# Attention's weight folding and first five pipeline steps moved into the tail of the stage before it, setup merged into the first stage, rows of x, out and the expert results in 4 KB pieces

## What was changed

It has four parts.

1. `setup` is gone as a block. Its loads and small operations are now in `gnn0`: of x, only graphs 0 to 3 are asked for ahead of the first adjacency load, and the other seven pieces, the shared weights, the routes and the biases follow between the loads of the first graphs. VectorE does its small operations behind its work in steps 1 to 6 of `gnn0`, and adding the shared weights to the routed ones moves from lag 0 to lag 1 on GpSimd.
2. `gnn1` and `gnn1_weights` are now a class whose bodies can be called from another block. The last seven steps of `ffn0` (its drain) get a tail: the first two do the weight folding on TensorE and VectorE, the other five do steps 0 to 4 of `gnn1`. The GpSimd and SyncE work of these steps follows their own work of `ffn0`. `gnn1`'s own block begins with step 5. The two copies of the pick patterns that ScalarE made are now GpSimd's.
3. To have room for both stages at once, the attention's large buffers (L, E, ET) share the memory of `ffn0`'s weight table WC, `residual` is a ring of 4 graphs in place of one for all 32, `f` is a ring of 4 in place of 2, and GpSimd fills `residual` at lag 4 in place of 1. `ffn0` takes its PSUM banks from those that `gnn1` uses from step 5 on.
4. x is handed over as (128, 64, 128), out comes back so, and the row numbers that the scatter targets are partition * 64 + tile in place of tile * 128 + partition. A piece of 8 tiles on one partition is then contiguous in DRAM, 4 KB.

```diff
-def gnn0(nc, outer, X, x_rest_in, ident, ..., weights_in, ...):
+def gnn0(nc, outer, X, ident, mhalf, lneps, rmseps, epsi, WC, WS, biases, ids, gnn0_weights, ffn0_weights, ffn0_weights_in, d):
...
+        def load_x(eng, k):
+            eng.dma_start(xs[:, 8 * k:8 * k + 8, :], d["x"][:, 8 * k:8 * k + 8, :]).then_inc(x_in[min(k, 2)], 16)
             @block.sync
             def _(sp):
-                load_ffn0(sp, ffn0_weights, ffn0_weights_in, d)
+                load_x(sp, 0)
+                sp.dma_start(eps[:, :], d["a_eps"].partition_broadcast(P)).then_inc(eps_in, 16)
...
+                        if isinstance(pair(g), int):
+                            if number(g) == 0:
+                                sp.dma_start(WS[:, :, :], d["WsT"]).then_inc(shared_in, 16)
+                            if number(g) == 1:
+                                sp.dma_start(idi[:, :], d["route"]).then_inc(small_in, 16)
+                                sp.dma_start(bs[:, :], d["bsT"]).then_inc(small_in, 16)
+                                sp.dma_start(biases[:, 0:EXPERTS0, :], d["brT"]).then_inc(small_in, 16)
+                            if number(g) < 7:
+                                load_x(sp, number(g) + 1)
+                            else:
+                                load_ffn0(sp, ffn0_weights, ffn0_weights_in, d)
...
+                    if (g := at(0)) and isinstance(pair(g), int) and number(g):
+                        first_steps(number(g) - 1)
...
             def _(pe):
-                pe.wait_ge(weights_in, 16 * 5)
+                pe.wait_ge(ident_ready, 2)
                 def body(at):
+                    if (g := at(2)) and isinstance(pair(g), int) and number(g) == 0:
+                        pe.wait_ge(weights_in, 16 * 5)
...
+HEAD_STEPS = 5
+HEAD_TAIL = 2
 def ffn0(...)
...
-                load_gnn1(sp, gnn1_raw, gnn1_raw_in, d)
+                following.load(sp)
+                ahead = following.sync(sp)
+                for i in range(HEAD_STEPS):
+                    ahead(peeled4(i))
...
-                sweep(dve, 7, body)
+                prepare, ahead = following.prepare_vector(dve), following.vector(dve)
+                def tail(k):
+                    if k < HEAD_TAIL:
+                        prepare(k)
+                    else:
+                        ahead(peeled4(k - HEAD_TAIL))
+                sweep(dve, 7, body, tail=tail)
...
                 sweep(pool, 0, body)
+                following.prepare_gpsimd(pool)
+                ahead = following.gpsimd(pool)
+                for i in range(HEAD_STEPS):
+                    ahead(peeled4(i))
...
-                sweep(act, 5, body)
+                sweep(act, 7, body, tail=tail)         # tail: ahead(peeled4(k - HEAD_TAIL)) for k >= HEAD_TAIL
-                sweep(pe, 6, body)
+                sweep(pe, 7, body, tail=tail)          # tail: prepare(k), then ahead(peeled4(k - HEAD_TAIL))
...
+        self.L, self.E = [cut(0), cut(1)], [cut(2), cut(3)]     # of big, the memory of WC
...
-                    if g := at(1):
+                    if g := at(4):
+                        if isinstance(pair(g), int) and number(g) == 0:
+                            pool.wait_ge(self.made, MADE)
-                        pool.wait_ge(normed, count(g, 2))
+                        pool.wait_ge(self.normed, count(g, 2))
+                        pool.wait_ge(self.weighted, count(g, 16, HEADS + 1, back=4))
...
-                sweep4(pe, 7, body)
+                    sweep4(pe, 7, self.tensor(pe), start=HEAD_STEPS)      # and so on each engine
...
-                    made(pool.iota(target[...], [[NODES, GRAPHS], [P, TILES]], base=k * TOKENS, channel_multiplier=1))
+                    made(pool.iota(target[...], [[TILES, GRAPHS], [1, TILES]], base=k * TOKENS, channel_multiplier=GRAPHS * TILES))
...
-        yt = rows_out[0:CHOICES * TOKENS, :].rearrange("(k j v t p) d -> k j v p t d", k=CHOICES, v=2, t=UNIT, p=P)
-        ot = out.rearrange("g n d -> (g n) d").rearrange("(j v t p) d -> j v p t d", v=2, t=UNIT, p=P)
+        yt = rows_out[0:CHOICES * TOKENS, :].rearrange("(k p j v t) d -> k j v p t d", k=CHOICES, v=2, t=UNIT, p=P)
+        ot = out.rearrange("p (j v t) d -> j v p t d", v=2, t=UNIT)
```

More of the change, by code:

```diff
@@ L49, in loads, with sweep @@
     return 16 * (pair(g) - back) + 16
-def sweep(eng, depth, body, units=GRAPHS):
+def sweep(eng, depth, body, units=GRAPHS, tail=None):
     first = (depth + 3) // 2 * 2
@@ L66, in sweep, with peeled4, sweep4 @@
         body(peeled(i))
-def sweep4(eng, depth, body, units=GRAPHS):
+        if tail:
+            tail(i - units)
+def peeled4(i, units=GRAPHS):
+    return lambda lag: (*graph(i - lag), (i - lag) % 4, (i - lag) // 4) if 0 <= i - lag < units else None
+def sweep4(eng, depth, body, units=GRAPHS, start=0):
     first = (depth + 7) // 4 * 4
-    def peeled(i):
-        return lambda lag: (*graph(i - lag), (i - lag) % 4, (i - lag) // 4) if 0 <= i - lag < units else None
-    for i in range(first):
+    peeled = peeled4
+    for i in range(start, first):
         body(peeled(i))
@@ L170, in gnn0 @@
         p_out = bank("a_pout")
+        x_in = [sem(f"a_x_in{k}") for k in range(3)]
+        eps_in, shared_in, small_in = (sem(n) for n in ("a_eps_in", "a_shared_in", "a_small_in"))
+        weights_in = sem("a_weights_in")
+        ident_ready = sem("a_ident")
+        loops_ready = sem("a_loops_ready")
+        shared_ready = sem("a_shared_ready")
+        table = sem("a_table")
         rms_weight = sem("a_rms_weight")
@@ L472, in body, with tail @@
                                                                   bias=biases[:, bass.ds(e, 1), 2 * l + k]).then_inc(relu[l + 1], 1)
-                sweep(act, 5, body)
+                ahead = following.scalar(act)
+                def tail(k):
+                    if k >= HEAD_TAIL:
+                        ahead(peeled4(k - HEAD_TAIL))
+                sweep(act, 7, body, tail=tail)
             @block.tensor
@@ L512, in body, with tail @@
                         mm.then_inc(product, 1)
-                sweep(pe, 6, body)
+                prepare, ahead = following.prepare_tensor(pe), following.tensor(pe)
+                def tail(k):
+                    if k < HEAD_TAIL:
+                        prepare(k)
+                    else:
+                        ahead(peeled4(k - HEAD_TAIL))
+                sweep(pe, 7, body, tail=tail)
 HEADS = 8
@@ L569, in gnn1 @@
[L569 to L601, removed]
@@ L919, in gnn1_weights @@
-def gnn1_weights(nc, outer, values_w, qk_all, qk_c, out_c, minus, part1, part2, queriesT, head_keys, raw, weights_in):
-    with ExitStack() as ctx:
+        self.V = two("c_V", [P, TILES, HEADS, D])
+        self.top = two("c_top", [P, TILES * HEADS])
+        self.peak = two("c_peak", [P, TILES * HEADS])
+        self.shift = two("c_shift", [P, TILES * HEADS])
+        self.total = two("c_total", [P, TILES * HEADS])
+        self.inv = two("c_inv", [P, TILES * HEADS])
+        self.z = two("c_z", [P, NODES])
@@ L922, in sb, with load, scratch @@
+        self.th = two("c_th", [P, NODES])
+    def load(self, sp):
+        load_gnn1(sp, self.raw, self.raw_in, self.d)
+    def scratch(self, ctx):
+        nc = self.nc
         def sb(name, shape, dt=F32):
             return ctx.enter_context(nc.sbuf_tensor(name, shape, dt))
-        def bank(name):
-            return ctx.enter_context(nc.psum_tensor(name, [P, 512], F32))
-        def sem(name):
-            return outer.enter_context(nc.semaphore(name))
-        fc_w, fp_w, fc_b, qk_w, q_b, k_b, fp_b = raw
@@ new lines, in scratch @@
+        self.fc_b_wide = sb("w_fc_b_wide", [P, HEADS, P])
+        self.key_cols = sb("w_key_cols", [P, P])
+        self.query_cols = sb("w_query_cols", [P, P])
+        self.key_ones = sb("w_key_ones", [1, P])
+        self.query_ones = sb("w_query_ones", [1, P])
+        self.pick_key = [sb(f"w_pick_key{b}", [P, HEADS]) for b in range(2)]
+        self.pick_query = [sb(f"w_pick_query{b}", [P, HEADS]) for b in range(2)]
+        self.in_part = [sb(f"w_in_part{k}", [P, 4]) for k in range(PARTS)]
@@ new lines, in prepare_tensor, with step @@
+    def prepare_tensor(self, pe):
+        fc_w, fp_w, fc_b, qk_w, q_b, k_b, fp_b = self.raw
+        def step(k):
+            if k == 0:
+                pe.wait_ge(self.raw_in, 16 * 7)
+                for h in range(HEADS):
+                    mm = self.nc.tensor.matmul(self.p_k[h // 4][:, (h % 4) * D:(h % 4 + 1) * D], fc_w[:, h, :], fp_w[:, h, :], start=True, stop=True)
+                    if h % 4 == 3:
+                        mm.then_inc(self.products, 1)
+                for h in range(HEADS):
+                    self.nc.tensor.matmul(self.p_qk[:, 2 * h:2 * h + 2], fc_w[:, h, :], qk_w[:, :], start=True, stop=True)
+            else:
+                pe.wait_ge(self.wide, 1 + 8 * PARTS)
+                for n, (to, of) in enumerate(((self.key_cols[:, :], qk_w[:, 1:2]), (self.query_cols[:, :], qk_w[:, 0:1]),
```

(121 more changed lines are left out.)

864 lines of the change are left out of this document (386 added, 478 removed).

## The program it belongs to

```python
# x (32,256,128): 64 tiles of 128 rows
x = x + graph_mlp(layernorm(x), adj)      # agg = eps*x + adj@x; silu(rmsnorm(agg@W1+b1)) @ W2 + b2
x = x + routed_mlp(layernorm(x), route)   # relu(x@Wi.T+bi); twice relu(shared + expert[route] + h); @Wo.T+bo
x = x + attention(layernorm(x), adj):     # 8 heads
    fp = x @ fc_w + fc_b                  # per head
    logits = fp@q_w + q_b + (fp@k_w + k_b).T
    a = softmax(leaky_relu(logits + (1-adj)*-1e9))
    return sigmoid(concat(a @ fp) @ fp_w + fp_b + x)
x = x + moe(layernorm(x)):                # a shared MLP and 2 of 8 experts (128 -> 512 -> 128, gelu), weighted
```

## Baseline

| | before |
|---|---|
| median of 3 runs | 1547.66 us (1546.37 to 1553.25) |
| profiled execution | 1551.69 us, span 1549.5 us |
| mean granted TensorE clock | 0.953 |
| TensorE matmul busy | 1361.3 us (88%) |
| VectorE busy | 1106.7 us (71%) |
| ScalarE busy | 1010.1 us (65%) |
| GpSimd busy | 557.1 us (36%) |
| DMA | 88.25 MB in 104622 packets, 89014 of them under 2 KB |

### One profiled run, no edit

The page is one execution under the profiler, slowest core; times in us unless marked ns, Lnnn a source line. Parts: engine busy times, 40 slices in busy tenths (PEclk is TensorE's granted clock), DMA queues, the critical chain, the costliest instruction groups (busy, mean ns, idle before and its releaser), DMA issues. The chain is left out here.

```text
span 1549.5 us, 40252 instructions
## 1 busy us (share of the span) xinstructions
PE 1361.3 (88%) x9480; PEld 1167.9 (75%) x9481; DVE 1106.7 (71%) x4475; ACT 1010.1 (65%) x2903; POOL 557.1 (36%) x869
## 2 busy tenths in 40 slices
PE   2999979999759999999999999969998599999940
PEld 1677769999728887778777788868888499999940
DVE  2999965666479998989898999767777344444435
ACT  0666646666459999999999999835454244444433
POOL 2778731111321121111121100027778355555530
PEclk9999989999869999999999999979999799999985
DMA  8323210000111111010111110043111322222239
GB/s 218 96 94 95 95 32 2 0 0 0 32 42 26 25 33 26 25 26 24 28 36 27 25 25 18 2 143 80 51 50 56 71 71 70 73 69 71 71 88 264
DMA packets 104622, 88.25 MB, mean 57 GB/s; under 512 B 10294, under 2 KB 89014, under 8 KB 104374
## 3 DMA queue, kind: packets, MB, share of 16 engines
q1 hardware_dynamic: 85286, 63.21, 15.1%
q0 software_dynamic: 8704, 17.91, 3.7%
q10 hardware_dynamic: 10512, 5.90, 1.5%
HBM read 56.50 MB, written 24.20 MB: 52 GB/s over the span
## 5 line engine op out<-in xcount | busy, mean ns | idle before, releaser
L890 PE MATMUL c_po<-c_V,c_ET 128*128 128x128 f32 x2048 | 275.2, 277 | 3.9 <-DVE c_z L691 1.3
L795 ACT ACTIVATE c_E<-c_L,c_shift 128x256 f32<-128x256 f32 x512 | 259.5, 517 | 0.0
L890 PEld LDWEIGHTS c_po<-c_V,c_ET 128*128 128x128 f32 x2048 | 248.6, 192 | 12.1 <-DVE c_z L691 6.6
L1571 ACT ACTIVATE e_hT<-e_ph,e_b 128x256 f32<-128x256 f32 x288 | 118.7, 470 | 173.4 <-PE e_ph L1601 172.5
L660 DVE CUSTOM_DVE_ANT_0 c_L<-c_pk,c_mask 128x256 f32<-128x256 f32 x512 | 206.2, 414 | 4.8 <-PE c_pk L848 4.6
L691 DVE SCALAR_TENSOR_TENSOR c_z<-c_po,c_inv,c_z 128x128 f32<-128x128 f32 x448 | 155.3, 347 | 45.9 <-ACT c_E L795 18.2
L667 DVE SCALAR_TENSOR_TENSOR c_L<-c_L 128x512 f32<-128x512 f32 x256 | 170.4, 675 | 2.2 <-PE c_pk L848 1.3
L781 ACT COPY c_ET<-c_pe 128x512 f32<-128x512 f32 x256 | 149.2, 583 | 32.6 <-PE c_pe L104 31.4
L1553 POOL DMA_INDIRECT rows_out<-e_y,e_to x144 | 140.0, 972 | 57.4 <-issue 57.4
L756 POOL TENSOR_TENSOR c_ve<-c_mv,lneps 128x2 f32<-128x2 f32 x32 | 15.9, 498 | 388.6 <-DVE c_mv L717 388.6
L104 PE MATMUL c_pe<-ident,c_E 128*128 128x128 f32 x1024 | 153.6, 273 | 0.0
(11 more groups left out here) (225 smaller groups left out, 2758.2 us busy)
## 6 DMA issues: line engine op xcount, KB each, us to landing
e_xg<-rows_in SPq DMA_DIRECT2D x72, 129.0 KB
a_AT<-in_adjT SPq DMA_DIRECT2D x32, 256.0 KB, 2.7
WC<-in_WrT SPq DMA_DIRECT2D x32, 256.0 KB, 2.8
c_AN<-in_adj SPq DMA_DIRECT2D x32, 256.0 KB, 2.6
f_y<-rows_out SPq DMA_DIRECT2D x16, 512.0 KB, 5.8
X<-in_x SPq DMA_DIRECT2D x8, 512.0 KB, 7.5
out<-X ACTq DMA_DIRECT2D x8, 512.0 KB, 4.7
c_queriesT<-c_qkT SPq DMA_DIRECT2D x32, 96.0 KB
```

The costliest lines, as they stand in the source:

```text
L795: act.activation(E[par(g)][:, t, h, :], L[par(g)][:, t, h, :], ACT.Exp, bias=shift[par(g)][:, n:n + 1], accum_out=total[par(g)][:, n:n + 1 ...
L890: mm = nc.tensor.matmul(p_o[i % 2][:, c:c + D], ET[w % 2][:, (2 * k + m) * P:(2 * k + m + 1) * P], V[par(g)][:, m, n % HEADS, :], start=(m ...
```

## Forecast, written ahead of the run

The prediction saw time to gain where no engine works for long: 13 us at the start, 11 us before attention and 4 us at the end, 28 us in all, giving 1520 us, range 1507 to 1534.

## Measured

Run time went down by 1.6%.

| | before | after |
|---|---|---|
| median | 1548.38 us (1546.37 to 1553.25, 4 runs) | 1523.54 us (1521.67 to 1526.51, 4 runs) |
| ratio | | 0.9837, 95% interval 0.9809 to 0.9865 |
| span of the profiled execution | 1549.5 us | 1524.7 us |
| DMA packets | 104622, 89014 of them under 2 KB | 75952, 56246 of them under 2 KB |

The kernel is 1.6% faster. Where the 24.8 us of the two profiled spans lie is read from four marks that both traces have: the first and the last product of the routed MLP (`b_Wo`), the first maximum of the logits, and combine's first load.

What follows compares the result with a forecast made beforehand.

Steps and rivals of the forecast that it cites:

- The start: the first aggregation 16 us earlier: Start of the kernel: with only 0.5 MB of x ahead of the adjacency tile, TensorE's first aggregation starts near 11 us.
- 3 to 4 us given back to VectorE for setup's small operations: Start: setup's small operations enter a stage where VectorE is busy 9.78 of 10 us, leaving net 13 us off.
- The middle: 26 us from the last product of the routed MLP to attention's first maximum become 11: Between routed MLP and attention: graph 1's transpose follows the last product directly, leaving a chain of about 11 us.
- The middle: 4 us for folding in steps of the drain that are still full: Routed MLP's drain: folding adds an estimated 4 us of TensorE work, leaving 11 us off in the middle.
- The end: 4 us, from four loads that each become about 1 us shorter: Combine: 4 KB pieces raise loads from about 302 to 346 GB/s, about 1 us less per turn, 4 us off.
- The steady stages keep their work: Stages outside start, middle and end: their work is unchanged, so the gains sum to 28 us.
- The feared slowing of the expert stage by scattered row addresses: Attention and expert stage: new rings and scattered addresses cost 1 to 2%; with a drain delay over 10 us, about 1552 us.

## Afterwards

### Why the prediction was right

The measured 1523.54 us lies 3.5 us above the forecast of 1520 us, which was a gain of 28 us. The main cause of the gain is that work which had a time of its own, with engines waiting, now runs beside other work: in the profiled traces 12.5 us at the start, 9.5 us in the middle, 3.9 us at the end, less 1.1 us in between, 24.8 us in all. The mechanisms held for the start and the middle; two terms were too small, one sum came out by steps that offset each other, and the end's term was rounded up.

- *The start: the first aggregation 16 us earlier, because less of x stands ahead of the adjacency tile that it needs.* It came at 10.6 us in place of 27.2 us, near the forecast 11 us. Part of that is luck: the forecast had the loads begin at about 4 us and run at 346 GB/s, while they began earlier and ran at 233 GB/s from 4 to 8 us. With all of x asked for ahead of the adjacency tile again, and nothing else undone, the last aggregation came at 198.3 us in place of 188.5 us (200.4 us in the kernel before), so the order of the loads is the main cause; an estimated 1.4 us of that run's delay belong to the 0.5 KB of epsilon, which stood behind x as well. The prediction's account of the wait in the kernel before was not exact: it had the tile queued behind x. There the tile was asked for only at 21.4 us, after SyncE had spent 4.4 to 18.0 us on asking for seven pieces of x, had met the other engines at the end of setup's block and had asked for four weight loads; from there it needed 4.7 us. So x held the tile back mostly by holding up the asking. In the run with x first in 4 KB pieces the asking was short and the queue long: the tile was asked for at 5.6 us and landed at 20.0 us.
- *The start: 3 to 4 us given back to VectorE for setup's small operations.* Mis-sized: from the first aggregation to the last the changed kernel needs 177.9 us, 4.7 us more than before. The operations that moved into this stretch took 3.7 us in the kernel before, where VectorE had no other work, and 5.3 us here; the conversion of the row numbers alone went from 0.18 to 1.20 us beside a sum of GpSimd. A second set of such operations, 3.7 us more of VectorE's time, moved the last aggregation by 4.1 us, which shows that this time is paid in full. With x loaded first the same stretch took 175.7 us at the same 5.3 us of moved operations, so some 2 us of the 4.7 go with when loads arrive: the changed kernel's VectorE waited 2.3 us for the shared weights there, and with x first it didn't. Moving two of these loads behind the second adjacency tile didn't win that back: the first hidden product came 2.5 us earlier, the last aggregation 0.7 us later, with TensorE at the lower clock from 22 to 26 us.
- *The middle: 26 us from the last product of the routed MLP to attention's first maximum become 11.* They became 10.2 us. What disappeared is the folding and the first graphs' statistics, normalised rows and transposes ahead of the qk product (16.8 us became 1.2); the chain from the qk product to the first maximum stayed at 9.0 us (9.2 before). With folding and the head of attention issued behind the drain and all else kept, the gap was 26.5 us and the kernel ran at 0.9899 of the time before in place of 0.9837, 9.6 us slower than the change.
- *The middle: 4 us for folding in steps of the drain that are still full.* The steps were full, as forecast, but the size was an estimate and too small. The folding cost 6.3 us there, all of its TensorE time; with 3.6 us of its products repeated there the routed MLP's products spanned 176.0 us in place of 172.4. The kernel before already had the better price in its trace, 7.2 us for the same products in a block of their own. So moving the folding saved little of TensorE's time, and the gain is the work of the other engines and their waits that now run beside the drain.
- *The end: 4 us, from four loads that each become about 1 us shorter.* Combine took 46.8 us in place of 50.7, 3.9 us less, and 50.7 us again with the rows in 512 byte pieces, so the pieces are the cause. The four loads that it waits for gave only 2.9 us of it, 0.1 us in one of them and 1.4 us in another. The forecast's own rates give 0.7 us for a load of 5.54 us, which it rounded up to 1, so that the total was met closer than its working.
- *The steady stages keep their work.* From the first maximum to combine's first load the changed kernel needs 1.1 us more. The logit products of attention span 552.2 us in place of 550.2; over six variants of the changed kernel that span lay between 550.5 and 552.9 us. Whether the smaller ring for the residual or the shared memory has a part in it was not tried.

So the sum of 28 us fell 3.2 us short in the profiled spans: 2.3 us for the folding in the drain, 0.5 us at the start, 1.1 us in the stages between and 0.1 us at the end, less 0.8 us by which the gap became shorter than forecast. The feared slowing of the expert stage by scattered row addresses did not appear: its last scatter came 264.9 us after its first, 265.9 us before.

### What to carry to other kernels

Steps of a following stage that are made of short operations and waits can gain nearly their whole length when they run in the drain of the stage before (16.8 us became 1.2), but TensorE work put into steps where TensorE never waits is paid in full (6.3 us). Price it so, from the row that shows it; that it would cost less in the last steps of the drain, where TensorE does wait, was not tried. Price operations moved beside a busy GpSimd from such a place too: here they took 5.3 us in place of 3.7. When the first operation of a kernel waits for a load, look at when that load was asked for, as well as at its time in the queue, and put small constants such as a scalar ahead of large inputs. One contiguous piece of 4 KB for each partition in place of eight of 512 bytes is worth having where loads set the turn: 3.9 us of 50.7 here.

### What the runs showed of the hardware

VectorE's copies of 8 columns took 0.15 us each where no cast of GpSimd ran beside them, but three of them took 1.83 us each while GpSimd cast tiles of 128x2048 in 1.9 us each. From the timelines of the changed kernel, both engines (start and length in us):

```profile
377.40 1.83 DVE L838 COPY w_key_cols<-w_fc_b 128x8 f32<-128x8 f32 x1
...
379.26 1.83 DVE L838 COPY w_key_cols<-w_fc_b 128x8 f32<-128x8 f32 x1
...
381.12 1.83 DVE L838 COPY w_key_cols<-w_fc_b 128x8 f32<-128x8 f32 x1
```

```profile
377.31 1.90 POOL L823 CAST c_queriesT<-w_pick_key 128x2048 bf16<-128x2048 f32 x1
379.15 1.91 POOL L822 CAST c_head_keys<-w_pick_query 128x2048 bf16<-128x2048 f32 x1
381.01 1.91 POOL L823 CAST c_queriesT<-w_pick_key 128x2048 bf16<-128x2048 f32 x1
```

Each long copy starts within 0.11 us of a cast's start and ends with it, while the memsets beside the same casts stay at 0.07 us and the 8-column copies that start just as one cast gives way to the next at 0.16 or 0.17 us. The Trainium skill, "SBUF — State Buffer", section "Who interferes with whom", says that a copy on VectorE can need the port pair it shares with GpSimd and is then blocked for the whole of GpSimd's instruction if that was issued first; the trace agrees, with 1.83 us against 1.90. It cost nothing here, since TensorE was the bound.

The size of the pieces shows in the rate. The kernel before and the changed kernel with its loads reordered so that all of x is asked for ahead of the first adjacency tile both have x ahead of the tile and the same weights in ScalarE's queue, the one with x in 512 byte pieces, the other in 4 KB pieces; the kernel before has the shared weights, 0.5 MB, among x besides. From 4 to 8 us they moved 346 and 412 GB/s, from 8 to 12 us 315 and 367 GB/s; x alone in 512 byte pieces ran at 290 GB/s (16 to 20 us, before). The reordered kernel with 4 KB pieces:

```profile
4.00:8.00 4.00, 0.00 (x0) 0.00 (x0) 0.00 (x0) 0.99 (x1) 0.00 (x0) 1.00 1.05 412
8.00:12.00 4.00, 0.00 (x0) 0.00 (x0) 0.00 (x0) 0.00 (x0) 0.00 (x0) 1.00 1.01 367
```

The Trainium skill, "DMA: Bandwidth & Descriptors", section "Specifications", puts the smallest transfer for the full rate at 512 bytes; these stretches differ from that, and the measurement decides.

SyncE can be held up as it asks. One 0.5 MB load of x took it a median of 1737 ns to ask for, up to 4229 ns, where seven of them in 512 byte pieces were asked for in a row:

```profile
L1709 SPq DMA_DIRECT2D X<-in_x x7: 492/1737/4229, 4.4 to 16.3; - x7
```

In 512 byte pieces, but spread over the first steps, and in 4 KB pieces, all eight in a row, it took 450 and 455 ns:

```profile
L216 SPq DMA_DIRECT2D X<-in_x x8: 435/450/805, 0.8 to 40.2; - x8
```

```profile
L216 SPq DMA_DIRECT2D X<-in_x x8: 409/455/707, 0.8 to 4.6; - x8
```

The first of these three is of the kernel before, the second of the changed kernel with its rows in 512 byte pieces again, the third of the reordered one. So it took both, many small pieces and no time between the loads; the changed kernel itself, with 4 KB pieces spread out, needs 433 ns.
